# Four layers of a convolution network: the norm inside the forward transform, 64-row tiles in its fold, loads issued earlier, and a split wait in the row scan

## The diff under test

- Load: the first 16 of a pair's 64 input tiles go to the second half of `arena`. They are fetched during the inverse of the pair before (at the start for the first pair), and the load block fetches the other 48. For this the last pair's first layers stand as code of their own behind the loop.
- Spline: the first three copies to `turned_x` and the first three chunks are issued in the block of `norm 0`; two small tables move out of `arena`.
- Forward: the norm of layers 1 and 3 runs inside it, on its own PSUM bank (bank 3, once the last tiles use only three). The tiles have four banks, not six; the fold has four. A fold matmul takes 64 rows by 32 columns of weights (before 128 by 64, half of them zeros), with 128 columns moving. The two engines share the spectrum rows of both images, with three copies for four. The mix weights are fetched at the end of the forward.
- Scan: the load of a chunk is issued ahead of the store; the flag of the normalised rows becomes one for each group of eight images.
- Start: the loads that the spline constants wait for are issued first and have a semaphore of their own.

```diff
...
         amp_t = ARENA[:, 64:76]
-        ws6 = ARENA[:, 76:88]
+        ws6 = stats[:, 0:12]
...
-                       (dw[:, :], c_dw[0]), (fh[:, :], c_fh1), (gh[:, :], c_gh[0]),
-                       (knot, grid.rearrange("(a k) -> a k", a=1).broadcast_to([P, KNOTS]))]
+                       (dw[:, :], c_dw[0]), (fh[:, :], c_fh1), (gh[:, :], c_gh[0])]
...
             @block.sync
             def _(eng):
+                for dst, src in knot_loads:
+                    eng.dma_start(dst, src).then_inc(S("knots_loaded"), 16)
                 for dst, src in const_loads:
...
+                for u in range(16):
+                    eng.dma_start(ARENA[:, 8192 + u * CH:8192 + (u + 1) * CH].rearrange("p (n f) -> p n f", f=P),
+                                  x_v[u]).then_inc(S("fetched_ahead"), 16)
...
-                eng.wait_ge(c_loaded, 16 * (len(const_loads) + len(block_loads)))
+                eng.wait_ge(S("knots_loaded"), 16 * len(knot_loads))
...
+        def fetch_ahead(eng, p):
+
+            for u in range(2 * LS):
+                eng.dma_start(AHEAD[u].rearrange("p (n f) -> p n f", f=P), x_v[p * (2 * NCH) + u])\
+                   .then_inc(S("fetched_ahead"), 16)
...
-                    with eng.Fori(0, 2 * NCH // LS) as t:
+                    def fetch(t, u):
+                        eng.dma_start(slot[u].rearrange("p (n f) -> p n f", f=P), x_v[it(t, u)])\
+                           .then_inc(loaded[u], 16)
+
+                    for u in range(LS):
+                        fetch(2, u)
+                    with eng.Fori(3, 2 * NCH // LS) as t:
                         for u in range(LS):
                             eng.wait_ge(free, it(t, u) + 1)
-                            eng.dma_start(slot[u].rearrange("p (n f) -> p n f", f=P), x_v[it(t, u)])\
-                               .then_inc(loaded[u], 16)
+                            fetch(t, u)
...
+                    eng.wait_ge(S("fetched_ahead"), (p + 1) * (2 * LS * 16))
+                    for t in range(2):
                         for u in range(LS):
-                            eng.wait_ge(loaded[u], (p * (2 * NCH // LS) + t + 1) * 16)
...
+                            turn(t, u, AHEAD[t * LS + u])
+                    with eng.Fori(2, 2 * NCH // LS) as t:
+                        for u in range(LS):
+                            eng.wait_ge(loaded[u], (p * (2 * NCH // LS - 2) + t - 1) * 16)
+                            turn(t, u, slot[u])
...
-        def fetch_weights(eng, p, layer, t):
...
+            if i >= 2:
+                eng.wait_ge(S("mixed"), weight_uses(p, layer) * 2 + i - 1)
+            eng.dma_start(RT[i % 2][:, 0:pack.shape[2]], pack[i]).then_inc(S(f"weights_{i % 2}"), 16)
...
+        def norm_vector(eng, p, layer, sums):
...
+        def norm_tensor(eng, p, layer, sums, n):
+
+            DV = NORM_LINKS[layer]
+            dch, pe_done = S(f"norm_chain_{layer}"), S(f"norm_pe_{layer}")
+            eng.wait_ge(dch, p * DV + (2, 6, 9)[n])
+            lhs, rhs = ((group, mv[:, 0:4:2]), (group, pvar), (wc, nshift))[n]
+            eng.matmul(sums[n], lhs[:, :], rhs, start=True, stop=True).then_inc(pe_done, 1)
+
+        def norm_scalar(eng, p, layer):
...
+                @block.sync
+                def _(eng):
+                    if layer == 2:
                         spill(eng, p)
-                elif layer in (1, 3):
-
-                    @block.sync
-                    def _(eng):
-                        fetch_weights(eng, p, layer, 0)
-
-                if layer in (1, 3):
...
+                    else:
+                        spline_fetch(eng, p, range(3))
...
+                    for n in range(2):
+                        norm_tensor(eng, p, layer, sums, n)
...
-        def spline_layer(p):
-
+        def spline_fetch(eng, p, chunks):
 
             spread = [S(f"spread_{k}") for k in range(3)]
...
+            def keep(k):
+                eng.dma_start(turned_x[:, k * KEPT * SC:(k + 1) * KEPT * SC],
+                              X[:, k * KEPT * SC:(k + 1) * KEPT * SC]).then_inc(kept[k % 4], 16)
+
+            for i in chunks:
+                k = i // KEPT
+                if i == 0:
+                    for first in range(3):
+                        keep(first)
+                if i % KEPT == 0:
+                    eng.wait_ge(kept[k % 4], (p * (NSC // KEPT // 4) + k // 4 + 1) * 16)
+                if i >= 3:
+                    eng.wait_ge(S("clamped"), (p * NSC + i - 2) * 3)
+                src = turned_x[:, i * SC:(i + 1) * SC].rearrange("(q c) n -> c q n", c=C)
+                for rows in range(0, P, C):
+                    eng.dma_start(U4[i % 3][rows:rows + C, :].rearrange("c (q n) -> c q n", q=Q), src)\
+                       .then_inc(spread[i % 3], 16)
+                if i % KEPT == 0 and k + 3 < NSC // KEPT:
+                    keep(k + 3)
...
-            src = PS[b * C:(b + 1) * C, e, 0:per * 2 * am].rearrange("p (k r a) -> p k r a", r=2, a=am)
-            for slot, rows, part, sign in ((0, 0, 0, 1.0), (0, 32, 1, -1.0), (1, 0, 1, 1.0), (1, 32, 0, 1.0)):
-                dst = vm_view(layer)[rows:rows + 32, slot, e, b * per:(b + 1) * per, :]
-                if e == 0:
-                    eng.activation(dst, src[:, :, part, :], ACT.Copy, scale=sign)
-                else:
-                    eng.tensor_scalar(dst, src[:, :, part, :], sign, None, ALU.mult)
+            src = PS[b * C:(b + 1) * C, e, 0:per * 2 * am].rearrange("p (k r a) -> p r k a", r=2, a=am)
+            modes = slice(b * per, (b + 1) * per)
+            if b < 2:
+                def copy(dst, src, sign):
+                    eng.activation(dst, src, ACT.Copy, scale=sign)
+            else:
+                def copy(dst, src, sign):
+                    eng.tensor_scalar(dst, src, sign, None, ALU.mult)
+            copy(vm_view(layer)[0:32, :, e, modes, :], src, 1.0)
+            copy(vm_view(layer)[32:64, 0, e, modes, :], src[:, 1], -1.0)
+            copy(vm_view(layer)[32:64, 1, e, modes, :], src[:, 0], 1.0)
...
-            TB = 6
+            T3 = NT4 - 12
+            bank = [t % 4 if t < T3 else t % 3 for t in range(NT4)]
+            held = [max([u for u in range(t) if bank[u] == bank[t]], default=-1) for t in range(NT4)]
...
+            sums = [PS[:, 3, 8 * n:8 * n + 2] for n in range(3)]
             KM = MODE_K[layer]
             use = p if layer == 1 else PAIRS + p
...
+                    eng.wait_ge(fold, (use + 1) * NG)
+                    fetch_weights(eng, p, layer, 0)
+                    eng.wait_ge(hfold, use * 2 + 2)
+                    fetch_weights(eng, p, layer, 1)
+
+                @block.gpsimd
+                def _(eng):
+                    eng.wait_ge(vturn, (use + 1) * 8)
+                    stand_alone(eng)
+                    eng.memset(STAGE_B, 0.0)
...
-                    for b in range(1, 8, 2):
+                        last = eng.bn_stats(stats[:, at * 6:at * 6 + 6], X[:, cols])
+                    last.then_inc(S("stats_done"), 1)
+                    eng.wait_ge(S("stats_done"), use + 1)
+                    stand_alone(eng)
+                    norm_vector(eng, p, layer, sums)
+                    for b in range(5, 8):
                         eng.wait_ge(vturn, use * 8 + b + 1)
-                        eng.tensor_copy(SPEC_T[:, b * CH:(b + 1) * CH], PS[:, b, :]).then_inc(vt_d, 1)
-                    eng.wait_ge(hfold, use * 2 + 2)
-                    for b in range(4):
-                        spectrum_rows(eng, 1, b, layer)
+                        eng.tensor_copy(SPEC_T[:, b * CH:(b + 1) * CH], PS[:, turned_bank[b], :]).then_inc(vt_d, 1)
+                    for e in range(2):
+                        eng.wait_ge(hfold, use * 2 + e + 1)
+                        for b in (2, 3):
+                            spectrum_rows(eng, e, b, layer)
...
                                 eng.wait_ge(fetched[piece(t)], (p + 1) * 16)
-                            if t >= TB:
-                                eng.wait_ge(tilec, use * NT4 + t - TB + 1)
+                            if held[t] >= 0:
+                                eng.wait_ge(tilec, use * NT4 + held[t] + 1)
                             for n in range(NT):
-                                last = eng.transpose(PS[:, t % TB, n * P:(n + 1) * P],
+                                last = eng.transpose(PS[:, bank[t], n * P:(n + 1) * P],
                                                      X[:, cols][:, n * P:(n + 1) * P], ident[:, :])
...
                         rhs = TURN[g % 2].rearrange("p (e n f) -> p e n f", e=2, f=P)
-                        o = PS[:, TB + g // 2 % 2, g % 2 * 256:g % 2 * 256 + 256]
                         for q in range(Q):
                             for e in range(2):
-                                last = eng.matmul(o[64 * e:64 * e + 64, :], dw[:, q * 64:(q + 1) * 64],
-                                                  rhs[:, e, :, q * C:(q + 1) * C], start=(q == 0), stop=(q == Q - 1))
```

(129 more changed lines are left out.)

103 lines of the change are left out of this document (67 added, 36 removed).

## What the kernel has to compute

```python
def reference(x, ...):                            # x: (16, 256, 256, 32) float32
    # 0: cubic B-spline (12 knots) of the normed x, channel by channel
    x = x + einsum('...ck,ck->...c', spline_bases(_gn(x), grid, 3), W)
    # 1: cosine transform along W, real Fourier transform along H, lowest 32 x 32 modes mixed
    v = _gn(x)
    vt = rfft(dct(v))[..., :32, :32]
    x = x + relu(idct(irfft(einsum('ijab,ejab->eiab', R, vt))) + v @ W1.T + b1)
    # 2: row by row down the image, 5 taps along W
    def step(carry, row):
        r = relu(conv_row(row + carry) + b2); return r, r
    x = x + scan(step, 0, rows of _gn(x))
    # 3: the lowest 16 x 16 modes of the 2-D Fourier transform mixed
    v = _gn(x)
    x = x + gelu(irfftn(mix(rfftn(v)[:, :16, :16])) + v @ W3 + b3)
    return x
# _gn: 16 groups of 2 channels, mean and variance over the image and the group
```

## Baseline

| | |
|---|---|
| time, median of 3 | 9312.49 us (9307.05 to 9316.55) |
| the profiled execution: time, span | 9315.69 us, 9314.1 us |
| TensorE matmul, busy | 7547.6 us (81%) |
| VectorE, busy | 6456.3 us (69%) |
| ScalarE, busy | 5532.2 us (59%) |
| matmuls of the scan (L1031), busy | 943.5 us |
| DMA, HBM traffic | 1024.60 MB read, 1572.75 MB moved by DMA, 168 GB/s over the span |
| mean granted TensorE clock | 0.909 |

### One profiled run, no edit

The page is one execution under the profiler, slowest core; times in us unless marked ns, Lnnn a source line. Parts: engine busy times, 40 slices in busy tenths (PEclk is TensorE's granted clock), DMA queues, the critical chain, the costliest instruction groups (busy, mean ns, idle before and its releaser), DMA issues. The chain is left out here.

```text
span 9314.1 us, 176409 instructions
## 1 busy us (share of the span) xinstructions
PE 7547.6 (81%) x65184; PEld 3617.8 (39%) x65184; DVE 6456.3 (69%) x9378; ACT 5532.2 (59%) x6368; POOL 620.5 (7%) x279
## 2 busy tenths in 40 slices
PE   5976986995897797697698699588888787778877
PEld 2243243243334224224324323333333555555555
DVE  6966976885896796696697688567766455555554
ACT  5943962981892693495297288177776444444444
POOL 0000000000000000000000000045554000000000
PEclk9988997997998898898899899799999898889988
DMA  6826844953871881783584485267777233444432
GB/s 193 213 69 215 217 113 157 227 124 138 235 172 59 267 207 48 243 216 86 194 222 116 158 225 138 115 226 249 245 244 250 105 108 116 155 155 154 145 132 105
DMA packets 751561, 1572.75 MB, mean 169 GB/s; under 512 B 59280, under 2 KB 322704, under 8 KB 715920
## 3 DMA queue, kind: packets, MB, share of 16 engines
q1 hardware_dynamic: 750736, 1561.70, 55.8%
HBM read 1024.60 MB, written 536.87 MB: 168 GB/s over the span
## 5 line engine op out<-in xcount | busy, mean ns | idle before, releaser
L511 ACT ACTIVATE arena<-arena,spline_knots 128x2048 f32<-128x2048 f32 x1536 | 2971.8, 1997 | 273.6 <-DVE arena L471 273.3
L528 PE MATMUL ps<-arena,spline_weights 128*32 128x512 f32 x24576 | 2746.3, 596 | 130.6 <-ACT arena L511 130.6
L471 DVE TENSOR_SCALAR arena<-arena,spline_knots 128x2048 f32<-128x2048 f32 x1536 | 2060.0, 1343 | 332.4 <-PE ps L528 181.9
L528 PEld LDWEIGHTS ps<-arena,spline_weights 128*32 128x32 f32 x24576 | 749.5, 111 | 2046.2 <-issue 1602.6
L1031 PE MATMUL ps<-images,w_taps 128*128 128x512 f32 x2048 | 943.5, 607 | 211.6 <-DVE images L1003 211.6
L1003 DVE SCALAR_TENSOR_TENSOR images<-ps,small,images 64x512 f32<-64x512 f32 x1024 | 767.9, 750 | 340.2 <-ACT images L956 194.3
L839 PE MATMUL ps<-images,wc_scaled 128*128 128x512 f32 x2048 | 962.2, 610 | 36.6 <-ACT arena L855 23.5
L602 DVE BATCH_NORM_STATS2 stats<-images 128x6 f32<-128x512 f32 x1024 | 615.5, 678 | 197.6 <-DMA images<-scanned 195.0
L679 ACT ACTIVATE arena<-ps 128x512 f32<-128x512 f32 x1024 | 532.4, 604 | 308.4 <-PE ps L620 308.2
L1031 PEld LDWEIGHTS ps<-images,w_taps 128*128 128x128 f32 x2048 | 367.0, 190 | 787.4 <-issue 666.8
L620 PE MATMUL ps<-ident,images 128*128 128x128 f32 x4096 | 524.6, 284 | 165.6 <-DMA images<-scanned 150.1
(11 more groups left out here) (118 smaller groups left out, 7278.7 us busy)
## 6 DMA issues: line engine op xcount, KB each, us to landing
arena<-turned_x SPq DMA_DIRECT2D x2048, 256.0 KB, 4.8
arena<-in_x SPq DMA_DIRECT2D x512, 256.0 KB, 4.4
turned_x<-images SPq DMA_DIRECT2D x128, 1024.0 KB, 7.4
mid<-images SPq DMA_DIRECT2D x32, 4096.0 KB, 27.6
images<-mid SPq DMA_DIRECT2D x64, 2048.0 KB, 14.4
scanned<-images SPq DMA_DIRECT2D x64, 2048.0 KB, 7.6
images<-scanned SPq DMA_DIRECT2D x128, 1024.0 KB, 11.8
out<-arena SPq DMA_DIRECT2D x512, 256.0 KB, 3.4
```

The lines of the kernel that those rows point to most:

```text
L471: eng.tensor_scalar(SQ[n % 4], U4[i % 3], ktab[:, at + d:at + d + 1], ktab[:, at + 3 + d:at + 4 + d], ALU.max, ALU.min).then_inc(clamped, 1)
L511: eng.activation(SQ[n % 4], SQ[n % 4], ACT.Square, bias=ktab[:, at + 8 + d:at + 9 + d]).then_inc(squared, 1)
L528: last = eng.matmul(PS[q * C:(q + 1) * C, i % 4 * 2 + part, :], diag[:, at:at + C], SQ[n % 4][:, q * SC:(q + 1) * SC], start=(d == 0 and p ...
```

## Timing with the edit

| | before | after |
|---|---|---|
| time, median of 4 | 9309.77 us | 8822.44 us (8808.77 to 8841.65) |
| the profiled execution: time, span | 9315.69, 9314.1 us | 8809.23, 8807.6 us |
| DMA, mean | 169 GB/s | 179 GB/s |
| mean granted TensorE clock | 0.909 | 0.921 |

What follows compares the result with a forecast made beforehand. The kernel was taken as stages closed by barriers, each piece worth what it takes from its own stage. Load 85, spline 85, fold 50, spectrum rows, norm and mix weights 145, scan 125, start 15: 505 off 9312 gives 8805 us, range 8690 to 8930.

Steps and rivals of the forecast that it cites:

- the scan: Scan: one flag per eight images frees 2 us a chunk, 64 times, 125 us; second group still waits about 1 us.
- the fold: Layer 1's forward: 64-row tiles could halve the fold; estimated 0.4 us a group, 6 us a pair, 50 us.
- layer 3: Layer 3's forward: spectrum rows, hidden norm and earlier mix weights give 8 us a pair; its fold waits for DMA anyway.
- the load: Between pairs: a quarter of the load fetched during the inverse, turned during the spill; about 12 us, seven times, 85 us.
- the start: Start of the kernel: the change there gives about 15 us.
- the head of the spline: Spline's opening before the first clamp: first copies go out with the norm; 11 us, eight times, 85 us.
- the discount for issuing four times as many matmuls: Layer 1's fold: halving cut to 0.4 us a group because four times as many small matmuls must be issued.
- The norm of layers 1 and 3: Forward of layers 1 and 3: the norm that stood alone, about 8 us, is hidden but for some 3 us.
- The spectrum rows: Forward of layers 1 and 3: the spectrum rows, 6.90 us, halve; 3.5 us a pair.
- The stated way to a slower kernel: Forward, scan, load: tiles not side by side, four banks stall transposes, 30 us a forward; load's gain lost; near 9400 us.

## Afterwards

### Why the prediction was right, and where two of its terms were not

The kernel was forecast at 8805 us, between 8690 and 8930; it took 8822 (9310 before). Most of the mechanism was right. That the total came so close was luck: the scan gave 88 us less than its term, and the fold, layer 3, the load and the start gave more than theirs.

- **The main cause of the gain is work taken off the ends of closed stages, and it was forecast.** Of 506 us in the profiled executions 183 came from the forward of layer 1, 91 from the load, 82 from the head of the spline, 76 from layer 3, 37 from the scan and 21 from the start.
- **Load, 85 us forecast, 91 measured.** The forecast was that a quarter of a pair's load, fetched during the inverse before it and turned while the spill drains, takes 12 us off each stage between pairs. While the spill drains the queues carry 414 GB/s; during the inverse they carried 1 to 3. With these tiles fetched behind the spill again the kernel took 8944 us, the stage between the pairs 103.1 us instead of 82.6 (before the change 95.6; the 7.5 us above that are put down to a wait for all sixteen tiles at once, which the undoing brought in, but no run shows that by itself).
- **Spline, 85 us forecast, 82 measured at its head.** The forecast was that the first copies to DRAM and back run beside the norm. With them issued in the spline's block again the stretch from the norm to the first clamp took 25.25 us instead of 15.02.
- **The fold was under-sized: 0.4 us a group forecast, 0.77 measured** (30.9 us down to 18.5 in 16 groups), in layer 1 99 us instead of 50. The step that failed was the discount for issuing four times as many matmuls. The 64 matmuls of a group in 1.16 us are 18 ns each, and half of the old 30.9 us, what the 64-row tiles could save at best by the forecast, would be 15.5: that leaves 3 us of 18.5 for the issue. With the old fold put back the kernel took 8910 us, and each layer 1 took 13.1 us more from its forward to the first sum of its inverse. It was also wrong that layer 3, which waits for DMA, would gain nothing from the fold: there the same stretch grew by 2.9 us a pair, 1.5 of them ahead of the mix. The Trainium skill, "TensorEngine Tiling (Array Packing)", section "Tiling Modes", lists 128x64 as two tiles and 64x32 as eight that work in parallel. The trace agrees in direction: the matmuls of the new form come every 18 ns, though each is on record with 274 ns, where the old ones, with twice the columns, came every 121.
- **The norm of layers 1 and 3 hid wholly.** 5 us a pair were forecast for it, with 3 left over. In layer 1 its 8.1 us between the forward and the mix became 0.3, and the stretch from the last fold to the second transform grew by 0.4. The spectrum rows, shared by two engines, gave 3.6 us, as forecast (3.5). Both are read from the two profiles; neither was undone by itself, and neither was the order of loads at the start.
- **The scan was over-sized: 125 us forecast, 37 measured.** The forecast was that one flag for each group of eight images takes 2 us a chunk off VectorE's wait for the normalised rows, and that only the second group still waits, about 1 us. It is the second group that waits, but 1.54 us, and the wait fell from 194.3 to 104.8 us in all, 1.4 us a chunk. With the store issued first, as before the change, the two flags take the scan from 1110.9 to 1020.6 us, 90 us and not 125: this size is 35 us of the miss. The other 53 are a cost that the forecast put at nothing, the load issued ahead of the store: with it the scan took 1074.0 us instead of 1020.6, the kernel 8822.4 instead of 8758.6. With load first and one flag for all images the scan took 1109.8 us, as before the change. So load first, meant to bring loads forward, gives nothing with one flag and costs 53 us with two.
- **How load first costs time.** The queue issues in order: a load waits until the store that frees its place has landed, and the next store stands behind that load. The store that was ready at 6004.6 us went out at 6011.2, 0.65 us behind the load. Then both are under way at once, the store takes 15.8 us to land instead of 7.6, and only then can the next load go: a loop of one landing and its issue, about 16.5 us. The engines alone would need 15.0. The loop closed only after eight chunks. Until then a chunk took 15.0 us, less than the 15.7 with the store first, but each load was still under way when the next store went out (8.6 us later, where it needs 10.5 to land). So the store landed later, the next load went out later, and the lead shrank until the store itself had to wait. With one flag the engines take 17.03 us a chunk, the load goes out 10.6 us ahead of the next store and lands in 9.7, and the two never meet. The Trainium skill, "DMA: Bandwidth & Descriptors", section "Anatomy of one DMA — SWDGE (gpsimd) path", says that a semaphore wait happens on the issuing sequencer before dispatch, not in the DMA engines. It says so beside another way of issuing than this queue's; the trace agrees here too, a ready store behind a waiting load is not issued. Throughput was not the limit: with the store first the scan moved 268 GB/s, with load first 251.
- **The stated way to a slower kernel did not come.** It had 64-row tiles that do not run side by side and transposes held up by four banks instead of six, 30 us a forward; the transposes of a forward took 33.0 us instead of 31.2. Its 9400 us does not follow from its terms either: 30 us in the eight forwards of layer 1, with nothing from load, fold and scan, would end near 9310, and in all sixteen near 9550.
- **Open:** the changed scan took 1056, 1058, 1066 and 1074 us in the profiles of four kernels that share its code, and before its stores began to wait they had 15, 13, 9 and 8 chunks of 15.0 us. The chunks behind are 1.6 to 1.7 us longer, so seven more short ones are some 11 of the 18 us. Why the lead holds longer in one than in another is not known. The changed kernel's own times spread over 33 us, against 7.5 with the store first; the same slip would fit, but those executions have no profile. An order that issues loads first and keeps them clear of the stores was not tried.

### What to carry to other kernels

When loads and stores share one in-order queue, put the transfer that is ready first in front of the one that waits, and look at the time to landing. If it doubles after a reorder, a loop of landings may have closed; it will show when the engines get faster, and perhaps only after some rounds, so read the first rounds and the later ones apart. Measure each part of a bundled change by undoing it alone; here the bundle hid a part that cost 64 us. Before discounting small row and column tiles for their issue, divide the busy time of a similar group by its count: many short matmuls were nearly free here.

### What the runs showed of the hardware

- The float32 fold of 64x32 tiles, laid out eight side by side with the two row halves into different banks, ran at 1.67 times the rate of the 128x64 tiles (30.9 to 18.5 us a forward), for four times as many matmuls of half the columns.
- A 2 MB store from `images` lands in 6.3 us alone, and in 15.8 us (median) behind a 2 MB load of 1 KB pieces that was issued 0.65 us before it; the load then takes 11.6 us, against 9.7 when it goes alone and 14.4 behind the store, which itself then lands in 7.6.
- Two such transfers that overlap only at their ends can drift together: with a load 8.6 us ahead of the next store the landings of the stores went from 6.3 to 16.1 us within six chunks; with 10.6 us ahead they stayed at 6.3 from the second store on. In another profile of the same scan they first stood near 8.2 us for six chunks.
- In the kernel before, the stretch from the last copy of the waves out of PSUM to the first sum of the inverse took 7.9 us in the second pair (1418.0 to 1425.9 us), at a granted clock of 0.61: the lower level of 1.2 GHz until 1424.1 us. In the fourth pair the same work took 4.9 us at 1.00. TensorE had been busy for 6.8 of the 11.1 us ahead of it in the one and for 6.6 of 10.8 in the other. Three pairs of eight lost time in this way before the change, 9 us in all, and four after it, 8 us.
